# Conditional adapter: the batch moved to the partitions, and the array used in halves

## The edit

Rows are now laid out as (batch, half of the sequence) on 128 partitions, so a tile is one sequence place of 128 (batch, half) rows, and two tiles (one "pair", 256 KB) are the unit; 16 pairs come in 11 groups of 1 or 2 pairs. One scale per batch is then a value per partition or per column. x is transposed in halves of 64 rows, the row sums of x are a product with a matrix of ones in the same form as the down product, the up product takes the unscaled `up_project` with a column of ones beside it (257 columns, 64 rows of the array), and `ug`, `ub` are applied behind it: VectorE multiplies in PSUM by `ug`, ScalarE makes `rowsum(act) * ub`, VectorE adds 2x, GpSimd adds the two. `ug` and `ub` are made by separate products, the first up product stands ahead of `ub`'s, and the `ub` products of ScalarE stand between the other work of its step. Only added lines are shown; the lines that go are those of the kernel above. `condT_cols` is `condT` as [C, 128], with each batch twice, and `condT_batches` as [C, 64].

```diff
+K2 = P // B
+NT = S // K2
+DC = D // P
+HALF = P // 2
+SIZES = (1, 1, 1, 1, 2, 2, 2, 2, 2, 1, 1)
+FILL = 4
+NG = len(SIZES)
+FIRST = [sum(SIZES[:g]) for g in range(NG + 1)]
+MAXP = max(SIZES)
+NP = FIRST[NG]
+LAST = NP - 1
+WARM = 6
+UB_SLOTS = 8
...
+    x_rows = x.rearrange("b (k s) d -> (b k) s d", k=K2)
+    out_rows = out.rearrange("b (k s) d -> (b k) s d", k=K2)
+    def tiles_of(first, pairs):
+        return slice(2 * first, 2 * (first + pairs))
...
+        xT_ps = psum("xT_ps", [P, 2, 512])
+        down_ps = psum("down_ps", [P, 2, 512])
+        up_ps = psum("up_ps", [P, 2, 2, 512])
...
         def _(sp):
+            for g in range(NG):
+                tiles = tiles_of(FIRST[g], SIZES[g])
+                sp.dma_start(x_sb[:, tiles, :], x_rows[:, tiles, :]).then_inc(x_in[g], 16)
+                if g == 0:
+                    sp.dma_start(down_cond[:, 1, :], down_beta).then_inc(down_cond_in, 16)
+                    sp.dma_start(dp_sb[:, :, :], down_project.rearrange("(c p) h -> p c h", p=P)).then_inc(dp_in, 16)
+                if g == 1:
+                    sp.dma_start(up_cond[:, 0, :], up_gamma).then_inc(up_gamma_in, 16)
+                if g == 2:
+                    sp.dma_start(up_cond[:, 1, :], up_beta).then_inc(up_beta_in, 16)
+            for g in range(NG - 1):
+                tiles = tiles_of(FIRST[g], SIZES[g])
+                sp.wait_ge(out_ready, FIRST[g + 1])
+                sp.dma_start(out_rows[:, tiles, :], out_sb[:, tiles, :]).then_inc(out_done, 16)
+            sp.wait_ge(out_done, 16 * NG)
...
+            def add_down(g):
+                cols = SIZES[g] * P
+                pool.wait_ge(scaled_ready, g + 1)
+                if g >= 2:
+                    pool.wait_ge(act_ready, g - 1)
+                nc.gpsimd.tensor_tensor(down_sum[:, g % 2, 0:cols], scaled[:, g % 2, 0:cols],
+                                        scaled[:, g % 2, cols:2 * cols], ALU.add).then_inc(down_sum_ready, 1)
+            def add_ub(n):
+                pool.wait_ge(resid_ready, n + 1)
+                pool.wait_ge(ub_part_ready, 2 * (n + 1))
+                tiles = tiles_of(n, 1)
+                nc.gpsimd.tensor_tensor(out_sb[:, tiles, :], out_sb[:, tiles, :], ub_part[:, n % UB_SLOTS],
+                                        ALU.add).then_inc(out_ready, 1)
+            add_down(0)
+            add_down(1)
+            for s in range(NG - 1):
+                if s < FILL:
+                    add_down(s + 2)
+                if s == NG - 4:
+                    add_down(NG - 2)
+                add_ub(FIRST[s])
+                if s == NG - 4:
+                    add_down(NG - 1)
+                if FILL <= s < NG - 4:
+                    add_down(s + 2)
+                for n in range(FIRST[s] + 1, FIRST[s + 1]):
+                    add_ub(n)
...
         def _(act_e):
+            act_e.dma_start(cond_sb[:, :], cond).then_inc(cond_in, 16)
+            act_e.dma_start(down_cond[:, 0, :], down_gamma).then_inc(down_cond_in, 16)
+            act_e.wait_ge(ones_ready, 1)
+            nc.scalar.activation(table_warm[:, :], ones[:, 0:1], ACT.Copy).then_inc(table_ready, 1)
+            for j in range(2):
+                act_e.dma_start(up_sb[j * H:(j + 1) * H, 0:D], up_project).then_inc(up_in, 16)
+            def move_xT(g):
+                cols = DC * 2 * SIZES[g] * HALF
+                act_e.wait_ge(xT_ps_ready, g + 1)
+                if g >= 2:
+                    act_e.wait_ge(down_ps_ready, g - 1)
+                nc.scalar.activation(xT[:, g % 2, 0:2 * cols].rearrange("d (m r p) -> d r m p", r=2, p=HALF),
+                                     xT_ps[:, :, 0:cols].rearrange("d r (m p) -> d r m p", p=HALF),
+                                     ACT.Copy).then_inc(xT_ready, 1)
+            def relu(g):
+                act_e.wait_ge(down_sum_ready, g + 1)
+                if g >= 2:
+                    act_e.wait_ge(up_ps_ready, FIRST[g - 1])
+                nc.scalar.activation(act[:, g % 2, 0:SIZES[g]].rearrange("h a p -> h (a p)"),
+                                     down_sum[:, g % 2, 0:SIZES[g] * P], ACT.Relu).then_inc(act_ready, 1)
+            def move_sum(n):
+                act_e.wait_ge(ug_part_ready, n + 1)
+                nc.scalar.activation(act_sum[:, n, :], up_ps[:, n % 2, :, D], ACT.Copy).then_inc(act_sum_ready, 1)
+            def scale_ub(n):
+                act_e.wait_ge(act_sum_ready, n + 1)
+                if n == 0:
+                    act_e.wait_ge(ub_ready, 1)
+                if n >= UB_SLOTS:
+                    act_e.wait_ge(out_ready, n - UB_SLOTS + 1)
+                for j in range(2):
+                    nc.scalar.activation(ub_part[:, n % UB_SLOTS, j, :], ub[:, :], ACT.Copy,
+                                         scale=act_sum[:, n, j:j + 1]).then_inc(ub_part_ready, 1)
+            move_xT(0)
+            move_xT(1)
+            relu(0)
+            move_xT(2)
+            relu(1)
+            for s in range(FILL):
+                move_sum(FIRST[s])
+                move_xT(s + 3)
+                scale_ub(FIRST[s])
+                if s + 2 <= FILL:
+                    relu(s + 2)
+            for s in range(FILL, NG - 4):
+                first, second = FIRST[s], FIRST[s] + 1
+                move_sum(first)
+                scale_ub(first)
+                move_sum(second)
+                relu(s + 1)
+                move_xT(s + 3)
+                scale_ub(second)
+            first, second = FIRST[NG - 4], FIRST[NG - 4] + 1
+            move_sum(first)
+            move_xT(NG - 1)
+            move_sum(second)
+            relu(NG - 3)
+            scale_ub(first)
+            relu(NG - 2)
+            scale_ub(second)
+            first, second = FIRST[NG - 3], FIRST[NG - 3] + 1
+            move_sum(first)
+            move_sum(second)
+            relu(NG - 1)
+            scale_ub(first)
+            scale_ub(second)
+            move_sum(LAST - 1)
+            move_sum(LAST)
+            scale_ub(LAST - 1)
+            act_e.wait_ge(resid_ready, NP)
+            act_e.dma_start(out_rows[:, tiles_of(LAST, 1), :], out_sb[:, tiles_of(LAST, 1), :]).then_inc(out_done, 16)
...
         def _(dve):
+            nc.vector.memset(warm_sb[:, :], 1.0).then_inc(warm_ready, 1)
+            nc.vector.memset(ones[:, :], 1.0).then_inc(ones_ready, 1)
+            nc.vector.memset(up_sb[:, D:D + 1], 1.0).then_inc(ones_ready, 1)
+            dve.wait_ge(condT_ps_ready, 1)
+            nc.vector.tensor_copy(condT[:, :, :], up_ps[:, 0, 0, 0:B].unsqueeze(2).to_broadcast(
+                [C, B, K2])).then_inc(condT_ready, 1)
+            dve.wait_ge(coef_ps_ready, 1)
+            nc.vector.tensor_copy(coef[:, :, :].rearrange("h k (b r) -> h k b r", r=K2),
+                                  up_ps[:, 0, 1, 0:2 * B].rearrange("h (k b) -> h k b", k=2).unsqueeze(3).to_broadcast(
+                                      [P, 2, B, K2])).then_inc(coef_ready, 1)
+            def scale_down(g):
+                cols = SIZES[g] * P
+                dve.wait_ge(down_ps_ready, g + 1)
+                if g == 0:
+                    dve.wait_ge(coef_ready, 1)
+                if g >= 2:
+                    dve.wait_ge(down_sum_ready, g - 1)
+                nc.vector.tensor_tensor(scaled[:, g % 2, 0:2 * cols].rearrange("h (k a p) -> h k a p", k=2, p=P),
+                                        down_ps[:, g % 2, 0:2 * cols].rearrange("h (k a p) -> h k a p", k=2, p=P),
+                                        coef[:, :, :].unsqueeze(2).to_broadcast([P, 2, SIZES[g], P]),
+                                        ALU.mult).then_inc(scaled_ready, 1)
+            def move_ug():
+                dve.wait_ge(ug_ps_ready, 1)
+                nc.vector.tensor_copy(ug[:, :], up_ps[:, 1, 0, 0:D]).then_inc(ug_ready, 1)
+            def move_ub():
+                dve.wait_ge(ub_ps_ready, 1)
+                nc.vector.tensor_copy(ub[:, :], up_ps[:, 1, 1, 0:D]).then_inc(ub_ready, 1)
+            def multiply_ug(n):
+                dve.wait_ge(up_ps_ready, n + 1)
+                if n == 0:
+                    dve.wait_ge(ug_ready, 1)
+                block_ps = up_ps[:, n % 2, :, 0:D]
+                nc.vector.tensor_tensor(block_ps, block_ps, ug[:, :].unsqueeze(1).to_broadcast([P, 2, D]),
+                                        ALU.mult).then_inc(ug_part_ready, 1)
+            def add_x(n):
+                dve.wait_ge(act_sum_ready, n + 1)
+                tiles = tiles_of(n, 1)
+                nc.vector.scalar_tensor_tensor(out=out_sb[:, tiles, :], in0=x_sb[:, tiles, :], scalar=2.0,
+                                               in1=up_ps[:, n % 2, :, 0:D],
+                                               op0=ALU.mult, op1=ALU.add).then_inc(resid_ready, 1)
+            def add_ub(n):
+                dve.wait_ge(act_sum_ready, n + 1)
+                for j in range(2):
+                    nc.vector.scalar_tensor_tensor(out=up_ps[:, n % 2, j, 0:D], in0=ub[:, :],
```

(257 more changed lines are left out.)

290 lines of the change are left out of this document (28 added, 262 removed).

## The program it belongs to

```python
# x (64, 64, 256) = (batch, sequence, D); cond (64, 128); H = 64, C = 128; all float32
dg, db = cond @ down_gamma, cond @ down_beta        # (64, H)
ug, ub = cond @ up_gamma, cond @ up_beta            # (64, D)
w_down = down_project[None] * dg[:, None, :] + db[:, None, :]
act = relu(einsum('bsd,bdh->bsh', x, w_down))
w_up = up_project[None] * ug[:, None, :] + ub[:, None, :]
return x + (einsum('bsh,bhd->bsd', act, w_up) + x)
```

## Baseline

| | us |
|---|---|
| median of 3 runs | 55.61 |
| span of the profiled execution | 53.8 |
| busy: PE / DVE / ACT / POOL | 47.7 / 42.0 / 33.8 / 33.9 |
| first x group (512 KB) landed, by the chain of waits | 8.52 |
| PE busy in the stretch 21.10 to 43.80 | 22.66 of 22.70 |
| last DVE add starts | 50.65 |
| store of 128 KB, issue to landing (median) | 2.2 |

### Its profile

One profiled execution on the slowest core, in us unless ns is written; L12 is line 12 of the kernel. 1 busy time (PEld: TensorE's weight loads), 2 busy tenths in 40 slices (PEclk: granted clock), 3 DMA queues, 4 the chain that ended last, 5 costly groups with the idle time before them and its releaser, 6 DMA issues.

```text
span 53.8 us, 1067 instructions
## 1 busy us (share of the span) xinstructions
PE 47.7 (89%) x315; PEld 34.4 (64%) x315; DVE 42.0 (78%) x74; ACT 33.8 (63%) x91; POOL 33.9 (63%) x75
## 2 busy tenths in 40 slices
PE   0899997999999998999999999999999999699600
PEld 0878396554765884489658866785778478388300
DVE  1009999999999999949993998499669939998900
ACT  1700294999998995499559955995598456460000
POOL 4659900069769997997767786768766698126000
PEclk9999999999999999999999999999999999999999
DMA  0579999999999600074009003800560074009993
GB/s 0 128 190 355 335 258 233 299 350 347 349 350 346 197 17 18 0 244 145 6 35 344 11 0 112 283 2 12 184 206 0 0 257 133 0 20 343 339 347 120
DMA packets 10117, 9.30 MB, mean 173 GB/s; under 512 B 1248, under 2 KB 10112, under 8 KB 10112
## 3 DMA queue, kind: packets, MB, share of 16 engines
q1 hardware_dynamic: 9968, 9.11, 54.8%
q10 hardware_dynamic: 144, 0.13, 1.0%
HBM read 4.95 MB, written 4.19 MB: 170 GB/s over the span
## 4 chain that ended last, share of the span: by engine, by line
PE 57%; DVE 18%; DMA 11%; issue 5%; SPq 3%
PE up_ps L587 17%; PE down_ps L549 13%; DMA x_sb<-in_x 11%; PE xT_ps L513 10%; PE ug_ps L533 8%; PE ub_ps L533 5%; DVE out_sb L427 5%; DVE scaled L437 5%; DVE down_sum L443 4%; DVE w_mul L418 3%; PE down_ps L566 2%; PE down_ps L557 1%; SPq L168 1%; SPq L169 1%; SPq L170 1%
## 5 line engine op out<-in xcount | busy, mean ns | idle before, releaser
L265 POOL TENSOR_TENSOR w_up<-w_mul,w_add 128x512 f32<-128x512 f32 x16 | 20.5, 1285 | 6.1 <-DVE w_mul L418 6.0
L587 PE MATMUL up_ps<-w_up,act 128*128 128x256 f32 x60 | 14.4, 382 | 0.5 <-DVE out_sb L427 0.5
L322 ACT ACTIVATE w_add<-ub_ps 128x512 f32<-128x512 f32 x16 | 9.5, 594 | 4.9 <-PE ub_ps L533 4.7
L587 PEld LDWEIGHTS up_ps<-w_up,act 128*128 128x128 f32 x60 | 10.8, 190 | 2.1 <-issue 0.8
L418 DVE TENSOR_TENSOR w_mul<-ug_ps,up_sb 128x512 f32<-128x512 f32 x16 | 10.9, 684 | 1.0 <-PE ub_ps L533 0.8
L427 DVE SCALAR_TENSOR_TENSOR out_sb<-x_sb,up_ps 128x512 f32<-128x512 f32 (+1 forms) x16 | 9.9, 648 | 0.3 <-PE up_ps L587 0.2
L549 PE MATMUL down_ps<-xT,dp_sb 128*64 128x256 f32 x64 | 8.9, 393 | 0.0
L437 DVE TENSOR_TENSOR scaled<-down_ps,coef 128x512 f32<-128x512 f32 x8 | 5.5, 687 | 3.5 <-PE down_ps L566 3.5
L513 PE MATMUL xT_ps<-ident,x_sb 128*128 128x128 f32 x56 | 7.6, 279 | 0.4 <-DMA x_sb<-in_x 0.4
L301 ACT ACTIVATE xT<-xT_ps 128x512 f32<-128x512 f32 x14 | 7.6, 581 | 0.0
L332 ACT ACTIVATE act<-down_sum 64x256 f32<-64x256 f32 x16 | 6.6, 413 | 0.3
(11 more groups left out here) (58 smaller groups left out, 53.4 us busy)
## 6 DMA issues: line engine op xcount, KB each, us to landing
x_sb<-in_x SPq DMA_DIRECT2D x8, 512.0 KB, 7.3
out<-out_sb SPq DMA_DIRECT2D x6, 512.0 KB, 3.0
out<-out_sb SPq DMA_DIRECT2D x3, 256.0 KB, 2.3
up_sb<-in_L_cond_up_project SPq DMA_DIRECT2D x2, 128.0 KB, 4.8
out<-out_sb SPq DMA_DIRECT2D x2, 128.0 KB, 2.2
up_cond<-in_L_cond_up_beta ACTq DMA_DIRECT2D x1, 128.0 KB, 2.1
up_cond<-in_L_cond_up_gamma SPq DMA_DIRECT2D x1, 128.0 KB, 2.5
dp_sb<-in_L_cond_down_project SPq DMA_DIRECT2D x1, 64.0 KB, 6.0
```

The source lines that it names most:

```text
L265: nc.gpsimd.tensor_tensor(w_up[:, 2 * n:2 * n + 2, :].rearrange("p q d -> p (q d)"), w_mul[:, n % W_SLOTS, :], w_add[:, n % W_SLOTS, :], A ...
L322: nc.scalar.activation(w_add[:, n % W_SLOTS, :], ub_ps[:, :], ACT.Copy).then_inc(w_add_ready, 1)
L587: last = mm(banks[n][:, (i % count) * D:(i % count + 1) * D], act[:, g % ACT_SLOTS, i, :], w_up[:, T * g + i, :], start=True, stop=True)
```

## Expected

TensorE was taken to bound the kernel before, TensorE and ScalarE together after. First multiply to about 9.6, then 4 x 2.4 + 11 x 2.0 = 31.6 to 41.2, about 4 behind, span 45.3, plus 1.8: 47.0 us, range 44.0 to 50.0.

## Timing with the edit

Faster: a run takes 17.5% less time than it did.

The kernel after takes 45.95 us (median of 4 runs, 45.87 to 46.68) against 55.61 before: a ratio of 0.8247, with a 95% interval of 0.8206 to 0.8288. The span of the profiled execution went from 53.8 to 44.0 us, 9.8 less.

A forecast was written before the change was run, and what follows sets the result against it.

The forecast's parts named there:

- The rival: Old kernel: VectorE's and GpSimd's work on w_up set the pace; halving it in 12 steps gives -3 us or more; no chance given.
- TensorE's terms a pair: TensorE's work per new pair: transposes, down and ones products and up product, together 1.7 to 1.95 us.
- the transposes: TensorE's transposes of x, per new pair: 0.5 us, half of 1.02.
- The up product: TensorE, per new pair: 0.2 to 0.45 us, two 257-column products against four 256-column ones in 1.73.
- The down and ones products: TensorE, per new pair: twice half of 1.01, so 1.0 us.
- The pace of 2.0 us a pair: Pairs after the single ones at the start: 2.0 us each, set by TensorE and ScalarE together, handshakes between nearly level engines included.
- The single pairs at the start: Start of the kernel: 2.4 us for each single pair, counted four times.
- The first piece of x: Start of the kernel: half the size and first, so it lands near 5 us instead of 8.5.
- The steps from there to the end of the first multiply: Start: transposes, copy, down product, scaling, sum, relu, up and first multiply follow one another, 4.6 us, to about 9.6.
- Behind the last multiply: End of the kernel: the last adds and the store of 2.2 add about 4 us, after 41.2.
- ScalarE's ub products: ScalarE, per new pair: two ub products at 0.41 us, within ScalarE's 1.8 to 1.9 us.
- The risk of a lower TensorE clock: Waits between level engines halve TensorE's clock: 3.6 us a pair, about 70 us; half the span so, about 58; slower 0.05.

## Looking back

### Why the prediction was right, and which terms were off

The prediction was 47.0 us (44.0 to 50.0), faster; measured were 45.95.

**The main cause, shown for the middle steps.** TensorE set the pace there before and after, and the change took 1.66 us out of each 5.10 us that it needs for two pairs (512 KB of x). In the new kernel, transposes of whole tiles cost 4.4 us (50.31) and the up product over the whole array 7.2 us (53.13), with the other engines' passes as they were; in the old kernel, leaving out most of the products that spread ug and ub gained 2.4 us (53.22). The rival, that the relief of VectorE and GpSimd made the gain, falls: taking 3.1 and 3.4 us of their work from the old kernel left its middle step at 5.09 against 5.10 us, and gained 0.97 us (54.65), at the end. Over the whole kernel the account by TensorE's work also closes: it lost 13.4 us of busy time and ended 12.9 us earlier, with 2.9 us of idle time ahead of that end before and 3.5 after. What is not shown is the start. In the old kernel the chain ran through VectorE for most of 14.5 to 21.1 us, with VectorE busy for 12.06 and TensorE for 12.24 of the 12.58 us from 8.52 to 21.10, and no run tried the earlier first products or VectorE's lighter work there by themselves.

**TensorE's terms a pair: total right, parts not.** Forecast were 1.7 to 1.95 us, measured 1.72. But the transposes were set at 0.5, the time of whole tiles, and take 0.245: products in the upper and the lower 64 rows of the array run beside each other. The up product was set at 0.2 to 0.45, whose upper end is half of the old 0.87 and whose lower end no row supports. It takes 0.53 in a group of two and 0.64 in a single one, since the instructions overlap in full but some 0.2 us come on top where TensorE goes from the column halves of the down product to the row halves of the up product. The down and ones products were set at 1.0 and take 0.94. The first two errors went opposite ways, so that the total fell into its range partly by luck. The Trainium skill, "TensorEngine Tiling (Array Packing)", Key Properties, says that different tiles can execute weight loads and products in parallel; the trace agrees, with 16 half transposes in 0.49 us where 8 whole ones took 1.02.

**The pace of 2.0 us a pair, set by TensorE and ScalarE together: this step failed.** It put 0.05 to 0.3 us a pair, the distance from 2.0 to TensorE's 1.7 to 1.95, on handshakes between four nearly level engines. The engines were nearly level, but the handshakes cost TensorE nothing: it was busy 10.06 of 10.06 us and the pair took 1.72. ScalarE did not set the pace with it. Its work was put at 1.8 to 1.9 us a pair and came to 1.58 (3.16 in a step of 3.44), and VectorE's was put at 1.75 and came to 1.61 (3.21). Only a faster TensorE meets the other engines: with the ones product left out in 10 pairs, 3.4 us of its busy time, the time fell by just 1.3 us (44.62), as a step stopped at 3.13 us with VectorE, ScalarE and GpSimd each busy for 3.08 to 3.11.

**The single pairs at the start: 2.4 us forecast, 2.83 measured** (the multiplies by ug start at 9.44 and, four pairs later, at 20.76 us). TensorE waits until 10.34 us for the fourth piece of x there, and then already transposes and multiplies groups of two pairs while the single ones go out. From the first multiply's end to the last one's, the sum had 31.6 us and the trace has 28.4 (10.14 to 38.50): four pairs at 2.83 and eleven at 1.55.

**Start and end.** The first piece of x was put at near 5 us, instead of 8.5 before; its transposes start at 3.9. The 8.52 us before were the landing of the second group of x, misread as the first. The first group's transposes write into `up_ps` and had started at 6.52, as the timeline of TensorE has it (start us, us):

```profile
6.52 1.66 PE L513 MATMUL up_ps<-ident,x_sb 128*128 128x128 f32 x8
8.57 1.09 PE L513 MATMUL xT_ps<-ident,x_sb 128*128 128x128 f32 x8 [0.39 <-DMA x_sb<-in_x]
```

So the first transposes moved by 2.6 us. The steps from there to the end of the first multiply were put at 4.6 us and took 6.2, in part because the first up product starts at 8.74 us, 1.1 after its relu has ended at 7.67, behind a down product and transposes that stand ahead of it in TensorE's order; the multiply was to end at 9.6 and ended at 10.14. Behind the last multiply 4 us were forecast and 5.5 came (38.50 to 44.0): VectorE still adds ub's two halves and 2x to the last pair, which ends at 40.60, GpSimd's queue of three adds ends at 40.92, and the stores follow. This is why 12.9 us on TensorE became 9.8 in the span. Together, 0.5 us more at the start, 3.2 less between the multiplies and 1.5 more at the end make the span 1.2 us shorter than forecast; that these errors partly offset each other is luck, and the 1.05 us between 47.0 and 45.95 is no measure of how well the steps were known.

**ScalarE's ub products** were set at 0.41 us each, from a copy of 256 columns, and show 0.50 with a scale per partition, 0.90 for two in a row. That cost nothing while TensorE set the pace.

**The risk of a lower TensorE clock** did not come about on the path: the grant was full to 38 us and fell to 0.50, which is 1.2 GHz, only after the last product had ended at 37.8.

### What to carry to other kernels

Where the chain is TensorE without a gap, price a change by its products alone, instruction by instruction, and let the other engines only set the floor: here 13.4 us off TensorE's busy time gave 9.8 of span, and the next 3.4 gave 1.3 of time. A scale that differs by batch needs no products of its own once the batch is on the partitions and the scale stands behind a shared product. Products in the two halves of the array ran beside each other (0.1075 us for each instruction of 257 columns against 0.2175 over the whole array), but each change between forms of the array seems to have a price. That speaks for putting products of one form side by side and for large groups, which no run tried.

### What the runs showed of the hardware

- Up products run in halves of the array overlap in full, the half transposes nearly (0.49 us for sixteen, where full overlap would give half of the 0.86 that eight whole ones take), and a change of form costs 0.15 to 0.2 us. This is read from the chains of three kernels, by how a part grows with its instructions. Row-half up products, behind the column-half down products: 0.64 us for four, 1.07 for eight, so 0.1075 each and 0.21 on top. Whole-array up products in the same place: 1.06 and 1.93, so 0.2175 each and 0.19 on top. Row-half transposes behind row-half up products: 0.49 for sixteen, and 0.24 for eight in the row below, so nothing on top; behind whole-array up products 0.64, so 0.15 more. Whole transposes behind row-half up products: 0.59 for four and 1.02 for eight, so 0.1075 each and 0.16 on top. Column-half down products behind row-half transposes: 1.02 for sixteen of 128 columns and 1.88 for sixteen of 256, so 0.86 for 128 columns more and again 0.16 on top. No run tried the change of form by itself, so that the part on top comes from it is inferred.

```profile
28.02 0.24 PE xT_ps L369 x8
...
30.14 1.07 PE up_ps L405 x8
```

- The Trainium skill, "TensorEngine Tiling (Array Packing)", Key Properties, says that changing the tiling mode drains TensorE; the trace agrees, with the 0.15 to 0.2 us above.
- By the same numbers a step of the kernel after pays two changes, 0.16 us to the down products and 0.21 to the up products, 0.37 in all, whether it holds one pair (an estimate from its parts, 0.24 + 1.02 + 0.64 = 1.90 us) or two (3.44, 1.72 a pair).
